# A transformer layer on eight cores: filler products, the skip weight and a weighted sum rearranged

## What was changed

(1) D_skip arrives as a column beside the small constants. GpSimd adds half of it to the negated sum S0 in one operation, after the last powers of Z, in place of the one-row product; the product of negS0 into ps_KT moves from ahead of the sums to ahead of `attention(0)`. (2) The `searched` fillers behind step 3 of the search go, as do the filler after the second group of turned powers, and the fillers between the products of the sums. (3) ScalarE does the second batch element's exponentials between the copies of PT and ZT, no longer behind `denominator(0)`. (4) VectorE forms the second reciprocal ahead of the last strike. (5) ScalarE copies wvf ahead of the first attnT and xt0, xn0 ahead of the second. (6) GpSimd centers w2 (w2c) behind xnb. (7) `yf` no longer waits for xtF, only the addition behind it. (8) The third pair's output is multiplied by its gate weight before its factor rsz is known, and one operation then multiplies by rsz and adds.

```diff
--- before.py
+++ after.py
@@ -91,11 +91,11 @@
 QUERY, NQUERY = pack({"center": D, "xT": TOK})
 FIRST, NFIRST = pack({"wq": D, "wkT": DV, "headmask": H})
 SMALL, NSMALL = pack({"s4": 4 * NS, "log_dt": 1, "powers": NP_, "mod_gate": 1, "g_ffn": 1, "b_ffn": 1,
-                      "b1": HC, "in_norm": 1, "out_norm": 1})
+                      "b1": HC, "in_norm": 1, "out_norm": 1, "D_skip": 1})
 CONST, NCONST = pack({"ident": P, "sel": T, "own_column": GROUP, "own_stride": T, "stacked": TOK, "halves": 2})
 TOKEN, NTOKEN = pack({"x": D, "forward": P})
 WEIGHT, NWEIGHT = pack({"wfilm": 4 * D, "wvT": DV, "sq": 4 * D, "wout": D, "w2": HC * D, "wrT": E, "inverse": 2 * TOK, "taps": 2 * P})
-ROW0, NROW0 = pack({"bq": D, "bk": D, "bv": D, "D_skip": D})
+ROW0, NROW0 = pack({"bq": D, "bk": D, "bv": D})
 ROWS, NROWS = pack({"b2": D, "g_in": D, "b_in": D, "g_out": D, "b_out": D, "eb": E, "enorm": PAIRS * D})
 
 
@@ -229,7 +229,7 @@
         halfneg = sb("halfneg", [P, 4])
         quarter = sb("quarter", [P, 1])
         mean_col = sb("mean_col", [P, 1])
-        half = sb("half", [1, T])
+        S0 = sb("S0", [P, 1])
 
 
         qbd = sb("qbd", [P, BC, H, T])
@@ -448,8 +448,6 @@
             v.memset(eps_row[:, 0:D], 0.0)
             v.memset(eps_row[:, D:D + 1], math.sqrt(RMS_EPS * D))
             v.memset(mean_col[:], 1.0 / D)
-            v.memset(half[:, 0:1], 0.5)
-            v.memset(half[:, 1:], 0.0)
             v.memset(negS0[:, 1:], 0.0)
             v.memset(ZT[0:NS, :, 0, :], 1.0)
             v.memset(ZT[NS:P, :, 0, :], 0.0)
@@ -518,8 +516,8 @@
             largest(1, ROUNDS - 1, R[:, 1, :])
             probabilities(0)
             inverted(0)
+            inverted(1)
             strike(1, ROUNDS - 1, R[:, 1, :])
-            inverted(1)
             probabilities(1)
 
 
@@ -541,10 +539,10 @@
             dve.wait_ge(s["spec_ready"], 1)
             v.tensor_tensor(spec[:], KF[:], ps_w[:, 0:D].unsqueeze(1).broadcast_to([P, 2, D]), ALU.mult).then_inc(s["specprod_ready"], 1)
             dve.wait_ge(s["conv_ready"], 1)
-            dve.wait_ge(s["xtF_ready"], 1)
             dve.wait_ge(s["film_sb"], 1)
             step(v.tensor_tensor(yf[:], ps_w[0:TOK, D:2 * D], film_out[:, 0, :], ALU.mult))
             beat["yf"] = steps[0]
+            dve.wait_ge(s["xtF_ready"], 1)
             v.tensor_tensor(xt[:], yf[:], xtF[:], ALU.add).then_inc(s["xt_ready"], 1)
             dve.wait_ge(s["xt_ready"], 1)
             stats(xt[:], 1).then_inc(s["xt_var"], 1)
@@ -675,10 +673,13 @@
             weighted(1)
             dve.wait_ge(s["zw_taken"], 2)
             added = mark(v.tensor_tensor(zsum[:, 0, :], zw[:, 0, :], zw[:, 1, :], ALU.add))
-            weighted(2)
-            dve.wait_ge(s["zw_taken"], 3)
+            dve.wait_ge(s["z_ready"], PAIRS - 1)
+            dve.wait_ge(s["msz_ready"], PAIRS - 1)
+            known = mark(v.tensor_tensor(zw[:, 2, :], ps_z[0][:, 0:D], gw[:, 2, :], ALU.mult))
+            dve.wait_ge(s["rsz_ready"], PAIRS - 1)
             need(added)
-            v.tensor_tensor(zsum[:, 1, :], zsum[:, 0, :], zw[:, 2, :], ALU.add).then_inc(s["zw_ready"], 1)
+            need(known)
+            v.scalar_tensor_tensor(zsum[:, 1, :], zw[:, 2, :], rsz[:, 2:3], zsum[:, 0, :], ALU.mult, ALU.add).then_inc(s["zw_ready"], 1)
             dve.wait_ge(s["z_ready"], PAIRS)
             dve.wait_ge(s["msz_ready"], PAIRS)
             v.tensor_tensor(zw[:, PAIRS - 1, :], ps_z[1][:, 0:D], enorm[:, PAIRS - 1, :], ALU.mult).then_inc(s["zw_ready"], 1)
@@ -779,37 +780,28 @@
             pe.wait_ge(s["s4_P"], 1)
             for b in range(BASE):
                 mm(ps_PT[:, b * D:(b + 1) * D], t1[:, b].rearrange("p c n -> p (c n)"), ident, start=(b == 0), stop=False)
-            searched(4, 5)
             pe.wait_ge(s["var_in_ready"], 1)
             mm(ps_w[0:TOK, D:2 * D], xT, center, start=True, stop=True).then_inc(s["xc_ready"], 1)
-            searched(6, 6)
             pe.wait_ge(s["s4_P"], 2)
             for b in range(BASE):
                 last = mm(ps_PT[:, b * D:(b + 1) * D], t2[:, b].rearrange("p c n -> p (c n)"), ident, start=False, stop=(b == BASE - 1))
             last.then_inc(s["s4_PT"], 1)
-            searched(8, 8)
             for i in range(2):
                 pe.wait_ge(s["s4_Z"], 2 + i)
                 for n, a in enumerate(range(1, 5) if i == 0 else range(5, STRIDES)):
                     last = tr(ps_ZT[i][:, n * D:(n + 1) * D], Z[:, BASE + a - 2].rearrange("p c n -> p (c n)"), ident)
                 last.then_inc(s["s4_ZT"], 1)
-                keep_busy(1)
+                if i == 0:
+                    keep_busy(1)
             pe.wait_ge(s["in_w"], 16)
             pe.wait_ge(s["b1_sb"], 1)
             mm(ps_film[0:DV, :], wvT, wfilm, start=True, stop=True).then_inc(s["wvf_ready"], 1)
-            pe.wait_ge(s["s4_ZT_sb"], 1)
-            pe.wait_ge(s["s4_Gb"], 1)
-            pe.wait_ge(s["in_row0"], 16)
-            mm(ps_KT[0:T, 3 * D:], negS0[:], ident, start=True, stop=False)
-            mm(ps_KT[0:T, 3 * D:], half[:], first_row("D_skip"), start=False, stop=False)
             keep_busy(1)
             pe.wait_ge(s["s4_PT_sb"], 1)
             pe.wait_ge(s["s4_ZT_sb"], 2)
             for g in range(GROUPS):
                 mine = slice(g * GROUP, (g + 1) * GROUP)
                 last = mm(ps_sums[:, g * BASE * GROUP:(g + 1) * BASE * GROUP], ZT[:, g].rearrange("p a d -> p (a d)"), PT[:, :, mine], start=True, stop=True)
-                if g % 3 == 1:
-                    keep_busy(1, 2 * P)
             last.then_inc(s["s4_sums"], 1)
 
 
@@ -830,6 +822,8 @@
                         keep_busy(1, 2 * P)
                 last.then_inc(s["u_ready"], 1)
 
+            pe.wait_ge(s["s4_P"], 3)
+            mm(ps_KT[0:T, 3 * D:], negS0[:], ident, start=True, stop=False)
             attention(0)
             attention(1)
             pe.wait_ge(s["in_ctxg"], 16)
@@ -887,6 +881,7 @@
 
 
             mm(ps_set[:, 0:E], wincT[:], wrT, start=True, stop=True).then_inc(s["winc_ready"], 1)
+            pe.wait_ge(s["in_row0"], 16)
             mm(ps_w[:, 0:TOK], first_row("bq"), ones[:, 0:TOK], start=True, stop=False)
             mm(ps_w[:, TOK:2 * TOK], first_row("bk"), ones[:, 0:TOK], start=False, stop=False)
             pulse("dve_step", beat["xt2"], 3)
@@ -1045,7 +1040,7 @@
             a(var_in[:, 3:4], ps_w[:, 2:3], ACT.Copy, bias=LN_EPS ** 2, scale=1.0 + LN_EPS).then_inc(s["var_in_ready"], 1)
             act.wait_ge(s["s4_G"], 1)
             a(Gb[:, 0, :], Ga[:, 1, :], ACT.Copy)
-            a(Gb[:, 1, :], Ga[:, 0, :], ACT.Copy, scale=-1.0, accum_out=negS0[:, 0:1]).then_inc(s["s4_Gb"], 1)
+            a(Gb[:, 1, :], Ga[:, 0, :], ACT.Copy, scale=-1.0, accum_out=S0[:]).then_inc(s["s4_Gb"], 1)
             load_table(ACT.Exp)
             magnitudes(HIGH)
             copy(b1col[:], ps_film[:, 0:HC], "b1_ready", "b1_sb")
@@ -1078,20 +1073,20 @@
 
             exponentials(0)
             copy(PT[:].rearrange("p b d -> p (b d)"), ps_PT[:, :], "s4_PT", "s4_PT_sb")
+            exponentials(1)
             turned_powers(0)
             turned_powers(1)
             denominator(0)
-            exponentials(1)
             denominator(1)
             selector(0)
             selector(1)
+            copy(wvf[0:DV, :], ps_film[0:DV, :], "wvf_ready", "wvf_sb", scale=small[0:DV, SMALL["mod_gate"]])
             copy(attnT[:, 0].rearrange("p c t -> p (c t)"), ps_score[0][:, 0:GC * T], "attn_ready", "attnT_sb")
-            copy(wvf[0:DV, :], ps_film[0:DV, :], "wvf_ready", "wvf_sb", scale=small[0:DV, SMALL["mod_gate"]])
-            copy(attnT[:, 1].rearrange("p c t -> p (c t)"), ps_score[1][:, 0:GC * T], "attn_ready", "attnT_sb", 2)
             act.wait_ge(s["xc_ready"], 1)
             act.wait_ge(s["rs_in_ready"], 2)
             a(xt0[:], ps_w[0:TOK, D:2 * D], ACT.Copy, scale=rs_in[0:TOK, 2:3])
             a(xn0[:], ps_w[0:TOK, D:2 * D], ACT.Copy, scale=rs_in[0:TOK, 3:4]).then_inc(s["xt0_ready"], 1)
+            copy(attnT[:, 1].rearrange("p c t -> p (c t)"), ps_score[1][:, 0:GC * T], "attn_ready", "attnT_sb", 2)
             copy(uT[0:DV, :], ps_q[0:DV, P:P + TOK], "u_ready", "uT_sb", BC)
             copy(KT[:], ps_KT[:, 3 * D:], "s4_KT", "s4_KT_sb", scale=2.0)
             copy(KF[:].rearrange("p i d -> p (i d)"), ps_KF[:, 0:2 * D], "s4_KF", "s4_KF_sb")
@@ -1206,6 +1201,7 @@
             pool.wait_ge(s["s4_mag"], 2)
             for high in (slice(BASE, BASE + 3), slice(BASE + 3, NP_)):
                 powers_of_z(1, high)
+            g.tensor_scalar(negS0[:, 0:1], col("D_skip"), 0.5, S0[:], ALU.mult, ALU.add).then_inc(s["s4_P"], 1)
             pool.wait_ge(s["in_tmask"], 16)
             step(g.tensor_scalar(tmask[:], tmask_u8[:], 1.0 / H, None, ALU.mult))
             pool.wait_ge(s["in_const"], 16)
@@ -1220,12 +1216,12 @@
                 g.tensor_scalar(r, r, gate_row, 1.0 - i, ALU.mult, ALU.add).then_inc(s["wvf_row"], 1)
             pool.wait_ge(s["wvf_row"], 2)
```

(7 more changed lines are left out.)

## The computation

```python
# 1. cross-attention, FiLM and a state-space convolution
scores = (x Wq)(ctx Wk)^T / sqrt(32)          # 4 heads x 32 tokens = 128 rows, 512 keys
probs  = softmax of the 32 largest of each row, zero elsewhere
c_t    = (mean of probs over heads) ctx Wv
x1     = layernorm(x) * (1 + g*scale_in(c_t)) + g*shift_in(c_t)
K      = 2 Re sum_n dC[d,n] * exp(dtA[d,n] * l)   # taps, l = 0..31
y      = causal_conv(x1, K) + x1 * D_skip         # by Fourier products
xt     = x + y * (1 + g*scale_out) + g*shift_out
xt     = layernorm(xt + gelu(layernorm(xt) W1 + b1) W2)
# 2. a small self-attention with float16 rounding
# 3. eight gated experts, worked on in four pairs
for e in range(8):
    oe  = rmsnorm(silu(h Wg[e]^T) * (h Wu[e]^T) @ Wd[e]^T, enorm[e])
    out = out + gates[:, e] * oe                  # gates: softmax of the 2 best
out = rmsnorm(out, out_norm) @ W_out^T
```

## The kernel as it stood

| what | value |
|---|---|
| time, median of 3 runs | 64.6 us |
| time of the profiled execution | 64.42 us |
| its span on the slowest core | 62.4 us |
| TensorE busy | 57.0 us |
| VectorE busy | 38.5 us |
| ScalarE busy | 32.2 us |
| GpSimd busy | 22.1 us |
| TensorE's share of the chain of waits | 80% |
| granted clock, stretches up to 55 us | 1.00 |

### One profiled run, no edit

The page is one execution under the profiler, slowest core; times in us unless marked ns, Lnnn a source line. Parts: engine busy times, 40 slices in busy tenths (PEclk is TensorE's granted clock), DMA queues, the critical chain, the costliest instruction groups (busy, mean ns, idle before and its releaser), DMA issues.

```text
span 62.3 us, 1193 instructions; the slowest of 8 cores (60.5 to 62.4 us)
## 1 busy us (share of the span) xinstructions
PE 57.0 (92%) x399; PEld 37.5 (60%) x399; DVE 38.5 (62%) x136; ACT 32.2 (52%) x98; POOL 22.1 (35%) x40
## 2 busy tenths in 40 slices
PE   5999789999999999999999999899999999997720
PEld 5997427868749996644597365442336518794500
DVE  4347989999998810328586426674999519536120
ACT  2659899985995183226655602244464453522200
POOL 2059499999870065021502420030000030324200
PEclk9999999999999999999999999999988888888855
DMA  0777799899999999999972000000000000000000
GB/s 0 213 123 170 226 340 361 263 341 373 295 358 326 379 326 347 326 347 316 389 274 105 0 0 0 0 0 0 0 0 0 11 0 0 0 0 0 0 0 21
DMA packets 2123, 9.70 MB, mean 156 GB/s; under 512 B 387, under 2 KB 1028, under 8 KB 1606
## 3 DMA queue, kind: packets, MB, share of 16 engines
q1 hardware_dynamic: 1974, 9.50, 47.3%
q10 hardware_dynamic: 144, 0.14, 0.6%
HBM read 9.60 MB, written 0.03 MB: 155 GB/s over the span
## 4 chain that ended last, share of the span: by engine, by line
PE 80%; DVE 8%; ACT 4%; issue 2%; POOL 1%; DVEq 0%; ACTq 0%
PE ps_y L722 9%; PE ps_score L938 7%; PE ps_y L712 6%; PE ps_y L957 4%; PE ps L938 3%; PE ps_film L938 3%; PE ps_y L706 3%; PE ps L810 3%; PE ps_film L706 3%; PE ps_att L948 2%; PE ps_q L948 2%; PE ps_score L820 2%; PE ps_w L957 2%; PE ps_q L828 2%; PE ps_y L885 2%
## 5 line engine op out<-in xcount | busy, mean ns | idle before, releaser
L722 PE MATMUL ps_y<-const-bfloat16-1.0 128*128 128x512 bf16 (+1 forms) x31 | 9.1, 329 | 0.0
L1008 ACT ACT_TABLE_LOAD x5 | 6.4, 1283 | 1.2 <-PEq L1318 1.2
L1166 POOL TENSOR_TENSOR rsz<-msz,halfneg 128x1 f32<-128x1 f32 x4 | 2.3, 568 | 12.9 <-ACT junk L1133 12.9
L712 PE MATMUL ps_y<-const-bfloat16-1.0 128*128 128x128 bf16 x47 | 5.0, 282 | 0.8 <-PEq L1318 0.8
L712 PEld LDWEIGHTS ps_y<-const-bfloat16-1.0 128*128 128x128 bf16 x47 | 4.5, 134 | 0.9 <-issue 0.7
L722 PEld LDWEIGHTS ps_y<-const-bfloat16-1.0 128*128 128x128 bf16 x31 | 4.1, 138 | 1.4 <-issue 1.0
L938 PE MATMUL ps_score<-wg,hT 128*64 128x512 f32 x16 | 4.6, 656 | 0.1
L630 DVE SCALAR_TENSOR_TENSOR sg<-th,ps_score 128x512 f32<-128x512 f32 x4 | 2.7, 684 | 2.9 <-ACT th L1123 2.9
L1123 ACT ACTIVATE th<-ps_score,rhalf 128x512 f32<-128x512 f32 x4 | 2.7, 687 | 2.8 <-PE ps_score L938 1.8
L492 DVE MATCH_REPLACE8 R<-top,R 128x512 f32<-128x512 f32 x6 | 4.0, 675 | 0.0
L488 DVE MAX8 top<-R 128x8 f32<-128x512 f32 x6 | 3.9, 679 | 0.0
(11 more groups left out here) (305 smaller groups left out, 144.0 us busy)
## 6 DMA issues: line engine op xcount, KB each, us to landing
wg<-in_wg SPq DMA_DIRECT2D x1, 2048.0 KB, 14.6
wu<-in_wu SPq DMA_DIRECT2D x1, 2048.0 KB, 20.1
wd<-in_wd SPq DMA_DIRECT2D x1, 2048.0 KB, 25.4
wpack<-in_wpack SPq DMA_DIRECT2D x1, 1076.0 KB, 8.5
rows<-in_rows SPq DMA_DIRECT2D x1, 580.0 KB, 8.8
ctxT<-in_ctxT SPq DMA_DIRECT2D x2, 192.0 KB, 4.4
ctxG<-in_ctxG SPq DMA_DIRECT2D x1, 384.0 KB, 8.1
w<-in_w SPq DMA_DIRECT2D x1, 256.0 KB, 5.3
```

The source lines that it names most:

```text
L712: mm(ps_y[:, 0:P], unit, unit, start=True, stop=True)
L722: mm(ps_y[:, 0:width], unit, many[:, 0:width], start=True, stop=True)
L1008: a(nothing[:, n:n + 1], ones[:, 0:1], func)
L1166: g.tensor_tensor(dst, src, halfneg[0:dst.shape[0], 0:dst.shape[1]], ALU.pow).then_inc(s[done], 1)
```

## On the chip

Run time went down by 1.2%.

The kernel took 63.91 us in the median (before, in the same set of runs, 64.59), a ratio of 0.9884 with a 95% interval of 0.9835 to 0.9932: 0.7 us faster, a gain clear of noise but under 2%. The forecast was 63.4 us. In all but three of the executions whose clocks were read, some core had a mean granted clock of 0.95 or less, and it nearly always was the slowest; the three without took 64.12 us (the kernel before), 62.23 (fillers alone taken out) and 63.00 (second exponentials alone moved), so single times compare only with this in mind.

The account below looks back on a forecast made before the run. From 10 to 30 us TensorE's single program order was taken as the bound, with prob(1) as second limit. About 1.1 us at the convolution and 0.1 for yf gave 64.6 - 1.1 - 0.1 = 63.4 us, range 62.9 to 64.2.

Parts of the forecast that it names:

- attention(0) 1.2 us sooner: Between the sums and attention(0): sums ending near 19.1 instead of 20.66, less 0.33 for negS0, leave 1.2 us for attention(0).
- The sums start 1.25 us sooner: TensorE's sums, which ran from 18.81 us: with nothing between ZT and them, they start about 1.25 us earlier.
- hardly later than before: ScalarE's ZT copies: behind the second exponentials, costing about 0.95 us, ZT ends at about 17.45 instead of 17.28.
- the second half of PT: TensorE reaches it without three fillers, so its copy starts at about 14.95 instead of 15.59, right behind the first exponentials.
- The sums lose two or three fillers of 0.11 us: TensorE's sums, 18.81 to 20.66 us before: they lose two or three fillers of 0.11, ending near 19.1.
- negS0 gives back 0.33 us: Behind the sums, ahead of attention(0): the moved negS0 product takes back 0.33 us of the sums' gain.
- attention(0) covers the later second probabilities: prob(1) ends at about 20.35 instead of 20.12, its strike waiting perhaps 0.25 us longer; attention(0), about 1 us long, covers that.
- yf, freed from xtF, is worth 0.1 us: At the convolution: yf was released by xtF, so no longer waiting for it brings about 0.1 us.
- The third pair's sum is worth 0 to 0.05 us: At the end: the sum comes 0.3 us sooner, but coef waits for the last factor until 57.83; gain 0 to 0.05.
- A fall of the clock for lack of fillers: TensorE pauses for ZT and prob(1), its clock falls for some us, doubled products give 65.6 us; slower by over 1%: 0.05.

## Review

### Why the prediction was right in its direction and too large in its size

**The main cause of the gain is the fillers that were taken out.** With them alone taken out of the kernel before, it took 63.78 us against 64.76, and on cores at full clock the output came 0.81 us sooner. The whole change brought 0.90 us there, and 0.7 us in the time. TensorE runs one program order, and between 12 and 21 us that order was the bound, as its chain of waits holds no other engine there: 1.52 us of that chain were fillers that the change takes out, products in the way and not waits filled. Little more than half came back, as GpSimd's powers are the next limit.

**Why it wasn't more: the second exponentials went in front of ZT.** The forecast had attention(0) 1.2 us sooner. It came 0.65 us sooner, and what follows, from the context (the product of the attention with ctx) on, 0.55. With ScalarE's second exponentials put back behind the first denominator, and everything else as changed, the output came another 0.54 us sooner, attention(0) stood the forecast 1.2 us ahead of the kernel before, and the kernel took 63.20 us. The move brought nothing: the second probabilities, which it could have made earlier, begin at 11.12 us with it and 11.27 without it (counted, as the other times of single cores below, from the start of the search's first maximum), and neither is waited for. In the kernel before, the same move alone costs 0.02 us, since TensorE is busy there with two small products and a filler until after ZT is copied. What delays ZT is ScalarE's order alone: on a core where the search began 0.23 us later the second exponentials started at the same time, right behind the copy of PT, though the chain of waits of another core names the search in front of them.

Steps of the forecast, one by one:

- *The sums start 1.25 us sooner.* In the timeline they started 0.94 sooner, in the chain, where the forecast read its 18.81, 1.09. The forecast saw that the exponentials delay ZT, but read "hardly later than before" as harmless; ZT's end had become the bound. Its last copy ended 0.13 us later than the forecast had it (9.19 us from the first maximum, against 9.06), and the first sum came 0.14 behind that. TensorE stood idle for 0.32 us. GpSimd, which the forecast left out of this stretch, held TensorE twice further up: for 0.20 us ahead of the second half of PT, whose copy so started 0.11 later than forecast (6.67 against 6.56 from the first maximum), and for 0.47 us ahead of the second half of ZT.
- *The sums lose two or three fillers of 0.11 us, and run 1.54 instead of 1.85.* This is the larger part of the miss. In the chain the sums took 1.97 us after the change, and 1.73 with the exponentials put back: of the 0.43 us missed, 0.24 came with the wait for ZT, 0.11 is a filler that lies behind the 20.66 us to which the 1.85 was counted (taking it off is right for attention(0), not for the sums), and 0.08 is what the fillers gave less than their length. The timeline says the same: from the first sum to the product behind the sums it is 1.95 us before, and 1.73 with the fillers alone taken out, so three fillers were worth 0.22. In the changed kernel this stretch took 1.90 us. There negS0's product comes next, which adds 0.09 (2.04 against 1.95 with D_skip moved alone), and after a wait the sums run 0.08 longer than without it (1.90 against 1.82 with the exponentials put back).
- *negS0 gives back 0.33 us.* It does: 0.34 in the chain, and the product of D_skip saves as much. With that part alone the output came 0.25 us sooner.
- *attention(0) covers the later second probabilities.* Right: they began 0.08 us later and weren't waited for.
- *yf, freed from xtF, is worth 0.1 us.* It was 0.15: from the convolution's first product to yf 0.84 us before, 0.69 after, and 0.84 in all three runs that left this part out. No run took it alone; before the change yf was released by xtF, after it by the convolution.
- *The third pair's sum is worth 0 to 0.05 us.* It is worth 0.21, since its undoing put the output from 48.96 to 49.17. The forecast took the last pair's factor (rsz) and coef, which is made from it, for the limit. Before the change coef was done 0.26 us before TensorE took up the last pair's products on a core at full clock, and with the change 0.05: the products of the first three pairs stood between, and those were what had to come sooner. The rows that the forecast used came from a core granted 0.81 there, where the distance was 0.11 (57.83 to 57.94) and the part was worth 0.14 (from the start of the last rsz to the last pair's products 1.10 us before, 0.96 after).
- *A fall of the clock for lack of fillers.* It didn't happen where the fillers went: all eight cores were granted 1.00 from 10 to 33 us, and core 1 up to 50. Core 6 was granted 0.50 from 36 to 41 us, but one core of the kernel before with only the second exponentials moved, which has all its fillers, was granted 0.56 in the same stretch.

The parts add up on a core at full clock: 0.81 (fillers), 0.25 (D_skip), 0.15 (yf) and 0.21 (third pair) less 0.54 (exponentials) are 0.88, where 0.90 was measured. So little is left for the other moved operations (the earlier reciprocal, the copies of wvf, xt0 and xn0, w2c), which no run took alone. The time gained 0.7: in the profiled runs the slowest core had 0.81 in the last part before, which cost it 1.6 us against the full clock, and 0.50 for some 7 us after, which cost it 2.1. Which of the two a core meets differs from run to run of one kernel, and no run told how much of the 0.2 us is chance.

ScalarE's part can be read from a rule too. The Trainium skill, "TensorE: Matmul & The Clock Gate", section "Architectural detail: the array is 16× 32×32, not 1× 128×128", says that ScalarE works strictly in the order of its queue. The trace agrees: with the exponentials in front, ZT's last copy started at 8.70 us from the first maximum, and at 7.98 without them, though its input was ready at the same time in both (the turning products started at 7.40).

### What to carry to other kernels

Where one engine's program order is the bound, look at what each filler stands in front of: those that fill a real wait cost nothing, the others at most their length, up to the next engine's limit (here 1.52 us of fillers in the chain brought 0.81). When such cover is removed, go through every producer again that was "early enough" before, and move nothing ahead of it unless someone waits for what is moved: the move that cost 0.02 us under the old cover cost 0.54 without it. Where a chain of waits names an engine, look in the code which event is asked for, and at a second core: a wait on a counter can be put down to its last step. And read a limit at the end of a kernel from a core at full clock as well as from the slowest one, as the two may wait for different things.

### What the runs showed of the hardware

Three fillers of 256 columns between products of 128x64 cost 0.07 us each (1.95 us with them, 1.73 without), less than their 0.11 us in the chain. The stretch of sixteen such products, up to the start of the product behind it, took 1.73 us when that one had 128 columns of weights and 1.82 when it had 32, where nothing had been waited for in either. In a plan such small products can't be priced alone.

The slowest core of every profiled run was one with a lowered clock, in two forms. Stretches of the profiled run after the change, cores 6, 7 and 5 (columns: stretch and its length, then busy time and instructions of PE, PEld, DVE, ACT, POOL, then the granted clock, the DMA share and GB/s):

```profile
36.00:41.00 5.00, 5.00 (x21) 2.94 (x20) 2.09 (x11) 0.76 (x4) 0.00 (x0) 0.50 0.00 0
45.00:55.00 10.00, 9.75 (x86) 5.38 (x83) 8.16 (x27) 5.47 (x13) 1.11 (x2) 1.00 0.00 0
...
45.00:55.00 10.00, 9.53 (x94) 5.76 (x90) 7.38 (x25) 5.37 (x16) 1.76 (x4) 1.00 0.01 2
...
36.00:41.00 5.00, 4.63 (x27) 2.59 (x29) 3.07 (x18) 1.41 (x7) 0.11 (x1) 1.00 0.00 0
45.00:55.00 10.00, 10.00 (x88) 6.18 (x86) 6.40 (x22) 4.70 (x14) 1.11 (x2) 0.81 0.01 2
```

Core 6 was granted 0.50, the lower level of 1.2 GHz, from 36 to 41 us, 0.84 in the mean from 41 to 46, and the full clock from 45 to 55. Core 5 had the full clock there and 0.81, between the two levels, from 45 us on, as core 7 had before the change from 46 to 55. Core 7 now kept the full clock in both stretches, and its span is 1.6 us shorter than core 6's. From 33 to 36 us, just ahead of its fall, core 6 was as busy as one can be (3.00 of 3.00 us), so no pause of TensorE is seen in front of it; why it fell stays open.

The Trainium skill, "TensorE: Matmul & The Clock Gate", section "Seeing it yourself", tells of a limit on peak current that takes a whole die to 13/16 of the clock, which is 0.81. The level agrees with the trace. The whole die doesn't, and the measurement decides: cores 6 and 7 of the die of core 5 had 1.00 from 45 to 55 us, in the same execution.
